# Second cross-attention's context keys packed in five tiles, first tiles loaded ahead, other orders of issue

## The edit

The 8 contexts of a core (616 rows) are taken as five tiles of up to 128 rows. They are loaded at the end of the first phase, turned at gate/up's start, multiplied with the key and value weights at its end (three tiles) and at self-attention's start (two). The keys are focused, sorted and masked within self-attention and stored; the last phase loads finished keys and values, 77 rows per unit. The first x tiles of three phases and the first h are loaded by the phase before into tiles that stay. The clearings of self-attention's stacks move into gate/up. Both `AT` tables have new numbers.

```diff
 # end of the first phase, SyncE
+            def first_of_next():
+                for b in range(2):
+                    sp.wait_ge(s_out[slot(b, R2)], 16)
+                sp.dma_start(K.first[:, :, :], xn3[0:2, :, :].rearrange("b (t p) d -> p (b t) d", p=P)
+                             ).then_inc(K.s_first, 16)
+                own_ctx = A["ctx_1024"][0:OWN, :, :].rearrange("b v d -> (b v) d")
+                sp.dma_start(K.cx[:, 0:KT - 1, :], own_ctx[0:(KT - 1) * P, :].rearrange("(j p) d -> p j d", p=P)
+                             ).then_inc(K.s_cx, 16)
...
 # gate/up: SyncE at its end, GpSimd after pair i, TensorE at start and end
+            sp.dma_start(K.h0[:, :, :].rearrange("p j t -> p (j t)"), hs[0, :, :]).then_inc(K.s_h0, 16)
+            sp.dma_start(K.x0[:, :, :], rows(x2, 0)).then_inc(K.s_x0, 16)
...
+            halves = [stack[:, t, :, :] for stack in (*K.Qs, *K.Ks) for t in range(NT)]
+            clearings = {CLEAR_FROM + n: part for n, part in enumerate(halves + [v[:, :, :, :] for v in K.vs])}
...
+                if i in clearings:
+                    pool.memset(clearings[i], 0.0).then_inc(s_z2, 1)
...
+            pe.wait_ge(K.s_cx, 32)
+            for j in range(KT):
+                for k in range(ND):
+                    to = gate[k][:, j * P:(j + 1) * P] if j < 4 else gate[2][:, k * P:(k + 1) * P]
+                    last = pe.transpose(to, K.cx[:, j, k * P:(k + 1) * P], K.ident[:, :])
...
+            for j in range(EARLY_KV):
+                if j == 2:
+                    pe.wait_ge(s_h, held(NI * PAIRS - BANKS) + 1)
+                for k in range(ND):
+                    last = pe.matmul((*tr, gate[0])[j][:, :], K.cT[:, k, j * P:(j + 1) * P], K.Xkv[:, k, :],
+                                     start=k == 0, stop=k == ND - 1)
...
 # self-attention: GpSimd, ScalarE, VectorE, TensorE
-            pool.wait_ge(s_h2[0], 1)
-            for p in range(2):
-                pool.memset(Qs[p][:, :, :, :], 0.0).then_inc(s_c, 1)
-                pool.memset(vs[p][:, :, :, :], 0.0).then_inc(s_c, 1)
-                pool.memset(Ks[p][:, :, :, :], 0.0).then_inc(s_c, 1)
...
+                    if n < 2 and i == 0:
+                        act.wait_ge(s_kf, KEYS_DONE)
                     act.activation(E[n % NE][:, :, :, :], S[u % 2][:, :], ACT.Exp).then_inc(s_ex[u % 2], 1)
...
+            def k_sorted(j):
+                if j == 0:
+                    dve.wait_ge(s_kf, KT + 4)
+                    dve.memset(idle[0][:, :], 0.0)
+                for hh in range(H):
+                    last = dve.max(kt[:, j * H + hh, :], kk[:, j, hh * HD:(hh + 1) * HD])
+                last.then_inc(s_kf, 1)
...
+            for j in range(FIRST_KV, KT):
+                for k in range(ND):
+                    last = pe.matmul(S[0][:, (j - FIRST_KV) * 2 * D:(j - FIRST_KV + 1) * 2 * D],
+                                     K.cT[:, k, j * P:(j + 1) * P], K.Xkv[:, k, :], start=k == 0, stop=k == ND - 1)
+                last.then_inc(s_ckv, 1)
...
 # last phase: loads, and what goes
+            def load_keys(p, b):
+                sp.dma_start(kvc[p][:, :], kvs[b * V:(b + 1) * V, :]).then_inc(s_kvc[p], 16)
...
-            schedule({AT["kmag"]: batch(k_magnitude), AT["kmax"]: batch(k_maximum),
-                      AT["kkeys"]: batch(k_keys), AT["ksort"]: batch(k_sorted),
-                      AT["kchosen"]: batch(k_chosen), AT["kfocus"]: batch(k_focused),
-                      AT["stats0"]: batch(stats_in), AT["xm"]: batch(normed_in),
+            schedule({AT["stats0"]: batch(stats_in), AT["xm"]: batch(normed_in),
...
-                pe.wait_ge(s_kvc[p], i + 1)
                 turn(p, xm)
```

More of the change, by code:

```diff
@@ L30 @@
 KEEP = max(int(0.7 * HD), 1)
+KT = -(-OWN * V // P)
+LASTV = OWN * V - (KT - 1) * P
 QMAX = 127.0
@@ L1233, in phase_gate_up @@
         OWN_PAIRS = OWN // 2
-        x = ring(XR, "x", [P, 2 * NT, D])
+        CLEAR_FROM = 12
+        EARLY_KV = 3
+        x = [K.first] + [sb(f"x{p}", [P, 2 * NT, D]) for p in range(1, XR)]
         xq = ring(XR, "xq", [P, 2 * NT, D])
@@ L1267, in phase_gate_up @@
         s_pk = sem("peak_parts")
+        s_ctr = sem("ctx_turned")
+        s_cT = sem("cT")
+        s_ckv = sem("ctx_kv_product")
+        s_z2 = sem("next_cleared")
         block = ctx.enter_context(nc.Block())
@@ L1328, in _ @@
                         clipped(i + AHEAD)
+                if i in clearings:
+                    pool.memset(clearings[i], 0.0).then_inc(s_z2, 1)
+            pool.wait_ge(s_z2, len(clearings))
+            for p in range(2):
+                pool.memset(K.Ks[p][:, :, :, 6 * HD:6 * HD + 3], 1.0).then_inc(s_z2, 1)
+                pool.memset(K.vs[p][:, :, :, HD:HD + 1], 1.0).then_inc(s_z2, 1)
         @block.scalar
@@ L1332, in _ @@
             act.activation(K.cexp[:, :], K.clip[:, :], ACT.Exp, scale=-1.0).then_inc(s_e, 1)
+            for k in range(ND):
+                act.wait_ge(s_ctr, 1)
+                act.copy(K.cT[:, k, 0:4 * P], gate[k][:, :]).then_inc(s_cT, 1)
+            act.copy(K.cT[:, :, 4 * P:KT * P], gate[2][:, 0:ND * P]).then_inc(s_cT, 1)
             act.wait_ge(s_sc, 1)
@@ L1364, in _ @@
                                    scale=sg[0:m, j:j + 1]).then_inc(s_si, 1)
+            for j in range(EARLY_KV):
+                act.wait_ge(s_ckv, j + 1)
+                act.copy(K.kv[:, j, :], (*tr, gate[0])[j][:, :])
         @block.vector
@@ L1433, in _ @@
             pe.transpose(tr[0][:, 0:P], K.peak[:, :].to_broadcast([P, P]), K.ident[:, :]).then_inc(s_g, 1)
+            pe.wait_ge(K.s_cx, 32)
[3 more added lines that the diff above has]
+                    last = pe.transpose(to, K.cx[:, j, k * P:(k + 1) * P], K.ident[:, :])
+            last.then_inc(s_ctr, 1)
             pe.wait_ge(s_sc, 1)
             turn(0)
+            pe.wait_ge(s_cT, 3)
             for i in range(PAIRS):
@@ L1454, in _, with phase_self @@
                         turn(i + 1)
-def phase_self(nc, K, x2, hs, x4s):
+            for j in range(EARLY_KV):
+                if j == 2:
[4 more added lines that the diff above has]
+                last.then_inc(s_ckv, 1)
+def phase_self(nc, K, x2, hs, x4s, kvs):
     PAIRS = OWN // 2
@@ L1506, in phase_self @@
         mr = sb2("mr", [P, NT, H])
-        vs = sb2("vs", [P, NT, H, 32])
-        E = [sb(f"E{n}", [P, 2, NT, T]) for n in range(NE)]
+        vs = K.vs
+        E01 = sb("E01", [P, 2, 2, NT, T])
+        E = [E01[:, 0, :, :, :], E01[:, 1, :, :, :]] + [sb(f"E{n}", [P, 2, NT, T]) for n in range(2, NE)]
         MR = 6 * HD
@@ L1569, in phase_self @@
         s_out = sem2("stored")
+        s_ckv = sem("ctx_kv_product")
+        s_kvo = sem("ctx_kv_out")
+        s_kln = sem("k_log")
+        s_ke = sem("k_exp")
+        s_kf = sem("k_focus")
+        s_kvs = sem("k_stored")
         block = ctx.enter_context(nc.Block())
         TURNS = 2
-        PRE = 9
         @block.sync
@@ L1594, in _ @@
                     sp.dma_start(rows(x4s, 2 * i + p), x4[p][:, :, :]).then_inc(s_out[p], 16)
+                if i == 0:
+                    store_keys()
+            for p in range(2):
+                sp.wait_ge(s_out[p], 16)
+                sp.dma_start(K.first[:, NT * p:NT * (p + 1), :], rows(x4s, p)).then_inc(K.s_x40[p], 16)
+            sp.wait_ge(s_kvs, 32)
             for p in range(2):
@@ L1599, in _ @@
                 sp.wait_ge(s_out[p], 16 * PAIRS)
-        AT = {"qk": 9422, "mt": [13128, 13129], "v": 9430,
[3 rows of a table removed]
-           "oturn": 15548, "down": 8658, "proj": 16184, "turn": 9176, "mr_act": [12112, 12721],
[6 rows of a table removed]
+        AT = {"qk": 10454, "mt": [14193, 14238], "v": 10665,
+          "s2": [14616, 14885, 15002, 15074, 15327, 15360, 15401, 15521], "st": [11206, 11530, 11724, 11914],
+          "av": [15119, 15371, 15550], "ao": 15606,
+          "s1": [12557, 12651, 12997, 13372, 13393, 13576, 13682, 14138], "back": 15880, "oturn": 16556,
+          "down": 9334, "proj": 17104, "turn": 10018, "mr_act": [14254, 14504], "q1": 10191, "k1": 10957,
[3 rows of a table added]
+          "kparts": 10428, "h": 6797, "so_dve": [10332, 10493, 10660, 10971],
+          "mx": [11233, 11292, 11432, 11492, 11493, 11858, 11927, 11971], "o": 14774, "x3": 7788,
+          "x4": 15480, "xn": 7796, "mparts": 12595, "qparts": 39589, "rstd": 39483, "xb": 39530,
+          "kmag": [7315, 7342], "kout": 9602, "kln": 9721, "kpow": 9770, "kmax": 8095, "kexp": 10159,
+          "kkeys": 9538, "ksort": [9962, 10325, 10878, 10956, 11079], "kchosen": 13177, "kfocus": 13334}
         PERIOD = 3700
@@ L1625, in batch, with once @@
             return lambda u: fn(u % 2, u // 2, *more)
+        def once(fn, *more):
+            return lambda u: fn(*more) if u == 0 else None
         @block.gpsimd
@@ L1630, in _ @@
             pool.memset(lneps[:, :], LN_EPS).then_inc(s_c, 1)
-            pool.wait_ge(s_h2[0], 1)
-            for p in range(2):
```

(127 more changed lines are left out.)

140 lines of the change are left out of this document (64 added, 76 removed), and 12 rows, old and new, of the table AT.

## What the kernel has to compute

```python
x = x + gated_delta_attention(layernorm(x))
x = x + softmax_cross_attention(layernorm(x), ctx)
x = x + quantised_ffn(layernorm(x))                 # gate/up, silu, down; scales from a global peak
x = x + self_attention(layernorm(x))                # 16 heads of 16
x = x + focused_linear_cross_attention(layernorm(x), ctx, ctx)
x = x + layernorm(x) @ mixing + bias

# inside the focused cross-attention, for the context:
k = ctx @ Wk.T; v = ctx @ Wv.T
k = abs(where(k >= 0, k, 0.01 * k)) + 1e-6
k = softmax(log(k) * focusing_factor, axis=-1) * k.mean(axis=-1)
k = keep_largest_per_head(k, 11 of 16)              # queries go the same way
kv = einsum('bnc,bnd->bcd', k, v);  y = q @ kv / (q . mean(k) + 1e-6)
```

## Baseline

| what | value |
|---|---|
| median of 3 runs | 1766.33 us (1764.31 to 1918.0) |
| profiled execution's own time | 1764.55 us |
| its span (slowest core, number 2) | 1762.8 us |
| other cores | 1754.1 to 1761.1 us |
| TensorE busy | 1547.6 us (88%) |
| VectorE busy | 1234.9 us (70%) |
| ScalarE busy | 956.2 us (54%) |
| GpSimd busy | 802.6 us (46%) |
| self-attention's first instruction | 1262.95 us |
| last phase's first instruction | 1604.51 us |

### Its profile

How to read it: one execution, slowest core, us unless ns; L and a number is a source line. 1 busy time by engine, 2 the same in 40 slices (tenths; PEclk the granted TensorE clock), 3 DMA queues, 4 the chain that set the end, 5 groups by cost and what they waited for, 6 DMA issues and landing times. The chain is left out here.

```text
span 1762.8 us, 31657 instructions; the slowest of 8 cores (1754.1 to 1762.8 us)
## 1 busy us (share of the span) xinstructions
PE 1547.6 (88%) x10022; PEld 1195.5 (68%) x10042; DVE 1234.9 (70%) x3532; ACT 956.2 (54%) x2471; POOL 802.6 (46%) x1672
## 2 busy tenths in 40 slices
PE   5799999999999999999999959999558888775877
PEld 5688888888888888888888734444236666653555
DVE  4367777777777676767676458999747767753996
ACT  3355555555555555655555548898514554453442
POOL 3556564656565656555564346676431211110121
PEclk9899999999999999999999969999769999997897
DMA  5244444423333433343331146222200101001010
GB/s 147 75 129 126 115 107 105 110 73 102 81 99 83 98 79 105 78 103 77 96 86 49 42 121 189 85 74 71 66 30 7 55 7 55 13 7 39 21 34 25
DMA packets 222102, 135.03 MB, mean 77 GB/s; under 512 B 76104, under 2 KB 220656, under 8 KB 221936
## 3 DMA queue, kind: packets, MB, share of 16 engines
q1 hardware_dynamic: 220272, 132.14, 28.1%
q10 hardware_dynamic: 1664, 0.86, 0.2%
HBM read 92.58 MB, written 40.37 MB: 75 GB/s over the span
## 5 line engine op out<-in xcount | busy, mean ns | idle before, releaser
L1007 PE MATMUL a_f<-a_xT,a_Wqgv 128*128 128x256 f32 x768 | 178.6, 382 | 0.1
L449 POOL TENSOR_TENSOR a_rstd<-a_mv,a_lneps 128x4 f32<-128x4 f32 x96 | 19.4, 202 | 311.8 <-DVE a_mv L750 311.8
L1007 PEld LDWEIGHTS a_f<-a_xT,a_Wqgv 128*128 128x128 f32 x768 | 140.9, 190 | 23.1 <-issue 6.6
L742 DVE BATCH_NORM_STATS2 a_stats<-a_x 128x6 f32<-128x256 f32 x384 | 134.1, 411 | 8.9 <-DMA a_x<-in_x 8.9
L488 POOL TENSOR_TENSOR a_Xb<-a_Xb,a_outer 32x14 f32<-32x14 f32 (+6 forms) x448 | 114.7, 256 | 35.1
L484 POOL TENSOR_TENSOR a_outer<-a_Xb,a_Gb 32x14 f32<-32x14 f32 (+6 forms) x448 | 112.9, 252 | 35.3
L1450 PE MATMUL b_g<-b_xT,k_wg 128*128 128x512 bf16 (+1 forms) x372 | 113.1, 383 | 15.7 <-DVE b_h L1410 14.0
L1410 DVE SCALAR_TENSOR_TENSOR b_h<-b_u,b_su,b_si 128x512 f32<-128x512 f32 (+1 forms) x128 | 92.9, 742 | 34.8 <-ACT b_si L1363 29.0
L1397 DVE TENSOR_REDUCE b_parts<-b_h 128x1 f32<-128x1024 f32 x96 | 115.8, 1207 | 0.0
L1450 PE MATMUL b_u<-b_xT,k_wu 128*128 128x512 bf16 (+1 forms) x376 | 113.4, 382 | 0.4
L1325 POOL TENSOR_TENSOR b_h<-b_upp,b_sip 128x512 f32<-128x512 f32 x64 | 81.3, 1271 | 68.8 <-PE b_t L1429 34.9
(11 more groups left out here) (354 smaller groups left out, 4337.4 us busy)
## 6 DMA issues: line engine op xcount, KB each, us to landing
a_x<-in_x SPq DMA_DIRECT2D x64, 256.0 KB, 3.8
a_xT<-in_xT SPq DMA_DIRECT2D x64, 256.0 KB, 5.5
xn_scratch<-a_xno SPq DMA_DIRECT2D x64, 256.0 KB, 3.0
b_x<-xn_scratch SPq DMA_DIRECT2D x32, 512.0 KB, 4.0
a_U_rows<-a_U SPq DMA_DIRECT2D x64, 128.0 KB, 1.8
a_N<-a_N_rows SPq DMA_DIRECT2D x32, 256.0 KB, 3.1
a_M<-a_M_rows SPq DMA_DIRECT2D x32, 256.0 KB, 3.6
h_scratch<-b_h SPq DMA_DIRECT2D x8, 768.0 KB, 7.5
```

Of the source, the lines that this page charges most:

```text
L742: dve.bn_stats(stats[n][p][:, t, :], x[s][:, t, :]).then_inc(s_st[n], 1)
L1007: last = pe.matmul(bank[:, at:at + T], Wqgv[:, m, k, :], xT[s][:, k, :], start=k == 0, stop=k == ND - 1)
```

## Forecast, written ahead of the run

VectorE was taken to pace the last phase, with waits at the seam before self-attention. Sum: 1766 - 34 - 4 - 10 - 3 + 11 = 1726, 2 us more from order: 1724 us, range 1700 to 1748.

## Measured

Change in run time: -2.2%.

| | before | changed |
|---|---|---|
| median of 10 runs | 1765.75 us | 1725.65 us |
| ratio, 95% interval | | 0.9782 [0.9763, 0.9800] |
| profiled execution's own time | 1764.55 us | 1732.35 us |
| its span, slowest core | 1762.8 us (core 2) | 1730.6 us (core 5) |
| VectorE busy, slowest core | 1234.9 us | 1213.5 us |

What follows compares the result with a forecast made beforehand.

Steps and rivals of the forecast that it cites:

- VectorE's key work in the last phase: Last phase: work on context keys leaves VectorE, the pacing engine, some 36 us, of which 34 us come off the path.
- First x tiles already resident: Last phase: first statistics waited 8.7 us for the load of x; with the first two tiles resident, 4 us gained.
- the context products taken off TensorE: Last phase: TensorE loses 18.4 us of products, so it does not take over; about 98 us of work left for it.
- The new order of the last phase: Last phase: the new order starts with fewer steps per chain, 2 us more gained.
- The seam between gate/up and self-attention: VectorE's waits of 4.2 us for h and 10.3 us for the reciprocal deviation go; two context products take some back: net 10 us.
- Key work in self-attention: Self-attention, first unit: five packed tiles cost VectorE 22 us; half, 11 us, counts against the gain.
- First tile of gate/up: Gate/up: its first tile loaded ahead, 3 us gained.
- Slower through the new order of self-attention: Self-attention: in-order waits cost each of eight units some 5 us, 40 us; with all 22 us exposed 1775 us; slower 0.04.

## Afterwards

### Why the prediction was right in sum and wrong in its parts

The kernel went from 1765.75 to 1725.65 us, ratio 0.9782 [0.9763, 0.9800]; 1724 us, range 1700 to 1748, was forecast. The main cause is the last phase: it fell from 156.3 to 129.7 us, because VectorE, which set its pace at 96 to 99% busy, lost the focusing and sorting of the context's keys. Leaving only that work out of the kernel before, with ScalarE's small part in it, shortened that phase by 27.0 us to 129.3 us. The Trainium skill, page Perfetto Trace Analysis, section Identifying the Most-Contended Engine, says to look for the engine with the highest occupancy and to optimise that one first; by that rule, the trace agrees, once occupancy is read per stretch (VectorE was 70% busy over the whole kernel).

Point by point:

- **VectorE's key work in the last phase, forecast as 36 us, of which 34 us count.** Mis-sized: VectorE's busy time there fell by 31.0 us (129.3 to 98.2 us), and 27 us came off the path. The prices were not at fault: the groups of key operations add up to 37.7 us in the trace before. They were added as if no two ran at once, but VectorE's instructions overlap in the trace: the 128 sorts of 156 ns, 20.0 us in sum, cover 10.5 us, all key operations together cover 34.9 us, and for 5.2 us of these another VectorE operation runs too. Nor was all of it work: the eight masks took 8.7 us, but only 0.42 us each where GpSimd was free. Six of the eight took 1.30 to 1.33 us, on every core, beside a GpSimd operation on a 128 x 512 tile, and ended 0.28 us behind it.
- **First x tiles already resident, 4 us; the context products taken off TensorE, taken for a plain relief.** The first term came: the phase's first statistics start 0.2 us after its beginning instead of 4.7 to 5.6 us. What failed is the step that put no cost on the loss of the products. With both changes the phase takes 129.7 us, with neither 129.3 us. The changed kernel enters the phase with TensorE's granted clock at 0.50 to 0.59 in the first 20 us and 0.67 in the next 20 us, on seven of eight cores, where the kernel before without key work had 0.74 to 0.76 and 0.81 to 0.90 on most. That is the level of 1.2 GHz for most of the first 20 us, and the same products with the query weights took 26.1 us instead of 16.8 us. Adding 18.3 us of products that nothing reads raised the clock to 0.84 and 0.90 and made the phase 5.0 us shorter, 124.7 us. The Trainium skill, page TensorE: Matmul & The Clock Gate, section What's actually happening, says "the default state is throttled, and activity releases the throttle"; by that rule, the trace agrees: with work put back on TensorE the clock of the first 20 us rose from between 0.50 and 0.59 to 0.84. So the loss of the products cost 5 us through the clock, and that hid the gain from the early x tiles: with products in both, the phase is 4.6 us shorter (124.7 against 129.3 us) than in the kernel before without key work. The order of the steps differs between those two as well. In the kernel before the clock over the phase was hardly higher (0.82 against 0.80 on core 2), but there VectorE set the pace. In the whole time the 5 us are not told from noise: with the added products its ratio to the kernel before is 0.9742 [0.9686, 0.9798].
- **The new order of the last phase, a further 2 us gained in the sum.** Not seen: with the old order put back in the changed kernel the phase takes 128.4 us, 1.3 us less.
- **The seam between gate/up and self-attention, 10 us net.** Too small. With the clearings of the stacks put back at the start of self-attention, that phase is 7.2 us longer and VectorE's wait for the reciprocal deviation is 7.6 to 10.5 us over the cores instead of 1.2 us, so nearly all of the wait counts. But self-attention without any key work is 324.1 us long, 15.7 us less than before. The other 8.5 us hold the wait for h (2.3 to 4.6 us over the cores in the trace before, none after) and the new order (1.7 us when undone), less what the two context products cost; they were not isolated further, and the phase differs by some 3 us between kernels of the same code.
- **Key work in self-attention, 11 us.** Measured 7.3 us, by leaving it out. Five packed tiles cost VectorE 16 to 17.5 us, not the 22 us that 5/8 of 36 us gave. The widest operations now take all five tiles in one instruction: the eight masks took 8.7 us, most of that beside GpSimd, and the one in their place takes 1.48 us. The share that counts, a little under half, was about as assumed.
- **First tile of gate/up, 3 us.** That phase is 2.7 us shorter than before. Four other versions of the changed kernel that ran this phase with the same code took 233.7 to 234.2 us, and the kernel before took 234.8 us in it with the key work of the last phase left out, so the gain is 0.6 to 2.7 us. It was not tried alone.
- **Slower through the new order of self-attention, 1775 us.** It did not come: with the old order put back the phase is 1.7 us longer, too little to tell from chance. The new order removed 21 us of TensorE's waits for the normalised tile and made 11 us of waits for the maxima.

The last phase was forecast 40 us shorter and came out 26.6 us shorter; self-attention was forecast 1 us longer and came out 8.4 us shorter. These errors of 13 and 9 us lie on opposite sides, and the time of 1724 us owes its closeness to that: it is luck.

### What to carry to other kernels

Find the stretch in which one engine is above 95% busy, and count what leaves that engine there: 31 us of its work gave 27 us, while 18 us of products taken off TensorE cost 5 us. When work leaves TensorE, look at the granted clock of the first stretches before booking a gain. Add up overlapping instructions by what they cover, not by group, and look at the shortest instance of an operation beside its mean (0.42 and 1.09 us for the mask). Work moved into the fill of an earlier phase cost a little under half its length here (7.3 of 16 to 17.5 us).

### What the runs showed of the hardware

- More TensorE work can make a phase shorter. With 32 more matrix instructions of 128 x 512 in the phase (18.3 us), its length fell from 129.7 to 124.7 us; the granted clock over the phase went from 0.79 to 0.90 on core 1.
- The cores repeat the clock's course closely. In the last phase of the changed kernel seven of eight cores show 0.50 or 0.59, 0.67, then 0.88 to 0.90 in the first three stretches of 20 us, with lengths from 129.5 to 130.0 us. The eighth, core 4, had 0.96 to 1.00 in its third to fifth stretch and took 126.0 us with the same instructions.
- VectorE and GpSimd can hold each other up. In the last phase of the kernel before, VectorE's mask of 77 x 256 elements took 0.42 us by itself. Beside a GpSimd operation on 128 x 512 elements (1.27 us) it took 1.30 to 1.33 us and ended 0.28 us after it, in six of eight units on all eight cores; that is 5.4 of the masks' 8.7 us.
- The same pair of engines meets at two places of self-attention in the changed kernel. VectorE operations on five numbers per row (`c_ks`) took 1.03 and 1.11 us beside GpSimd, where the reciprocal just ahead took 0.18 us. GpSimd's operation took 1.69 and 1.68 us there and 1.39 to 1.40 us in the six other units; with the key work left out of self-attention it took 1.39 to 1.41 us in all eight. That holds on every core; why VectorE's small operations are long there was not tried. Core 2:

```profile
1280.31 1.69 POOL L1732 TENSOR_TENSOR c_qf<-c_qf,k_Qs 128x512 f32<-128x512 f32 x1 [7.55 <-ACT k_Qs L1767]
...
1280.89 0.18 DVE L1980 RECIPROCAL c_ks<-c_ks 128x5 f32<-128x5 f32 x1
1280.99 1.03 DVE L1981 TENSOR_SCALAR c_ks<-c_ks 128x5 f32<-128x5 f32 x1
...
1313.54 1.48 DVE L1993 TENSOR_TENSOR c_E<-k_cT,c_oT 128x1280 f32<-128x1280 f32 x1
...
1314.35 1.68 POOL L1732 TENSOR_TENSOR c_qf<-c_qf,k_Qs 128x512 f32<-128x512 f32 x1 [6.65 <-ACT k_Qs L1767]
...
1314.94 1.11 DVE L1995 TENSOR_TENSOR c_ks<-c_ks 128x5 f32<-128x5 f32 x1
```
